# A fused attention and expert block: the first group rebuilt, with the next pair's h turned through DRAM

### Which function is being tuned?

```python
x = x + tanh(g_xattn[0]) * attention(ctx, ctx, layernorm(x))     # 128 keys, softmax, no projections
h = layernorm(x)
shared = relu(h @ up_w) ** 2 @ down_w                            # 512 -> 1024 -> 512
latent = h @ fc1_w                                               # 512 -> 256
routed = (latent @ expert_w) * sum(top2(h @ gate_w)) @ fc2_w   # 256 -> 256 -> 512
x = x + tanh(g_ffn[0]) * (layernorm(shared + routed) * ln_gamma + ln_beta)
```

### Which lines change?

In group 0 the order of the calls is new on every engine. TensorE transposes the two q behind the first and second up products, makes the scores behind the third, and the two attention products stand around the first latent product; the down products of the two batches alternate. Its transposes of h are gone: h of batches 2 and 3 takes the road through DRAM as in the later groups. VectorE makes both q before it makes the remainders of the output weights. GpSimd takes the remainders of v ahead of those of the down weights, and the reciprocal roots between them.

```diff
--- before.py
+++ after.py
@@ -322,9 +322,9 @@
             return (up_bank + [lat_bank])[UP_AT[j]]
 
         def exp_at(n, b):
-            return tok_bank[:, b * TOK:(b + 1) * TOK] if is_second(n) else down_bank[b][:, 0:TOK]
-
-        turned_h_bank = [tok_bank, ctx_bank]
+            return down_bank[b][:, 0:TOK]
+
+        turned_h_bank = tok_bank
         turned_half_bank = [latT_bank, up_bank[1]]
         turned_expert_bank = latT_bank
         out_w_bank = down_bank
@@ -398,7 +398,9 @@
                 sp.dma_start(h_scratch[b], normed[:, b, :]).then_inc(h_written[b], 16)
 
             def load_h_blocks(n, b):
-                sp.wait_ge(h_written[b], 16 * (n - 1))
+                sp.wait_ge(h_written[b], 16 * n)
+                if n == 1:
+                    sp.wait_ge(lo_ready["down0"], lo_done("down0"))
                 for a in range(BLOCKS):
                     sp.dma_start(h_blocks[quarter(a), b, :, :], blocks_of(h_scratch[b])[a]
                                  ).then_inc(h_blocks_loaded[b], 16)
@@ -465,6 +467,9 @@
             for b in range(PAIR):
                 load_ctx_blocks(2, b)
                 load_ctx(2, b)
+            for b in range(PAIR):
+                write_h(1, b)
+                load_h_blocks(1, b)
             for b in range(PAIR):
                 write_q(2, b)
             for b in range(PAIR):
@@ -583,14 +588,8 @@
 
             def transpose_h(n, b):
                 pe.wait_ge(h_ready, nth(n, b))
-
-                if b:
-                    pe.wait_ge(x1_ready, nth(n, b))
-                else:
-                    pe.wait_ge(qT_ready, nth(n, b) if is_first(n) else nth(n, b) + 1)
-                    if not is_first(n):
-                        pe.wait_ge(probs_lo_ready, nth_split(n, PAIR - 1))
-                transposed(turned_h_bank[b], normed[:, b, :], hT_made)
+                pe.wait_ge(qT_ready, nth(n, b))
+                transposed(turned_h_bank, normed[:, b, :], hT_made)
 
             def transpose_h_half(a):
 
@@ -689,9 +688,7 @@
 
             def down(g, b, j):
 
-                if j == 0 and is_first(g):
-                    pe.wait_ge(exp_ready, nth(g, b) + PAIR)
-                elif j == 0 and not is_last(g):
+                if j == 0 and not is_last(g):
                     pe.wait_ge(probs_lo_ready, nth_split(g, b) + PAIR)
                 elif j == 0:
                     pe.wait_ge(y_gamma_ready, nth(g, b) - PAIR)
@@ -714,29 +711,27 @@
 
                 g, n = 0, 1
                 up(g, 0)
+                transpose_q(n, 0)
                 up(g, 1)
+                transpose_q(n, 1)
                 up(g, 2)
-                transpose_q(n, 0)
+                scores(n, 0)
+                scores(n, 1)
                 up(g, 3)
-                transpose_q(n, 1)
-                scores(n, 0)
+                attend(n, 0)
                 latent(g, 0)
-                scores(n, 1)
+                attend(n, 1)
                 down(g, 0, 0)
                 latent(g, 1)
                 transpose_latent(g, 0)
+                down(g, 1, 0)
                 down(g, 0, 1)
-                attend(n, 0)
                 transpose_latent(g, 1)
+                down(g, 1, 1)
                 down(g, 0, 2)
-                attend(n, 1)
+                down(g, 1, 2)
                 down(g, 0, 3)
                 routed(g, 0)
-                down(g, 1, 0)
-                transpose_h(n, 0)
-                down(g, 1, 1)
-                transpose_h(n, 1)
-                down(g, 1, 2)
                 down(g, 1, 3)
                 routed(g, 1)
 
@@ -844,11 +839,6 @@
             def exponentials(n, b):
                 act.wait_ge(neg_max_ready, nth(n, b))
                 act.wait_ge(rstd_ready["x"], nth(n, b))
-                if is_second(n):
-
-                    act.wait_ge(qT_ready, nth(n, PAIR - 1))
-                    if b:
-                        act.wait_ge(probs_lo_ready, nth_split(n, b) - 1)
                 act.activation(exp_at(n, b), down_bank[b][:, 0:TOK], ACT.Exp, bias=neg_max[:, b, :], scale=rstd["x"][:, b, :],
                                accum_out=exp_sum[:, b, :]).then_inc(exp_ready, 1)
 
@@ -856,7 +846,7 @@
                 act.wait_ge(hT_made, nth(n, b))
                 if not is_first(n):
                     act.wait_ge(lat_made, nth(n, b) - PAIR)
-                copied(hT_hi[:, :, tokens(b)], chunks(turned_h_bank[b]),
+                copied(hT_hi[:, :, tokens(b)], chunks(turned_h_bank),
                        hT_hi_ready)
 
             def shifted_q(n, b):
@@ -961,29 +951,29 @@
                 g, n = 0, 1
                 relu(g, 0)
                 square(g, 0)
+                for b in range(PAIR):
+                    v_hi_part(n, b)
                 split_hi("down0")
-                v_hi_part(n, 0)
                 relu(g, 1)
                 square(g, 1)
                 split_hi("down1")
-                v_hi_part(n, 1)
                 relu(g, 2)
                 square(g, 2)
+                for b in range(PAIR):
+                    exponentials(n, b)
                 split_hi("down2")
                 relu(g, 3)
-                exponentials(n, 0)
                 square(g, 3)
                 scaled(g, 0)
-                exponentials(n, 1)
                 split_hi("down3")
+                latT_hi_part(g, 0)
                 scaled(g, 1)
-                latT_hi_part(g, 0)
+                scale_affine()
                 latT_hi_part(g, 1)
-                scale_affine()
                 for b in range(PAIR):
                     shifted_q(n + 1, b)
-                hT_hi_part(n, 0)
-                hT_hi_part(n, 1)
+                for b in range(PAIR):
+                    whole_hT_hi(n, b)
 
             def both(g):
                 n = g + 1
@@ -1118,11 +1108,11 @@
 
             def turn_h(n, b):
                 def turned_is_free():
-                    if n == 2:
+                    if n == 1:
                         dve.wait_ge(lo_ready["down1"], lo_done("down1"))
                     else:
                         dve.wait_ge(hT_lo_ready, nth(n, b) - PAIR)
-                turn_blocks(hT_whole[:, b, :, :], h_blocks[:, b, :, :], h_blocks_loaded[b], n - 1, n, b, hT_made, turned_is_free)
+                turn_blocks(hT_whole[:, b, :, :], h_blocks[:, b, :, :], h_blocks_loaded[b], n, n, b, hT_made, turned_is_free)
 
             def whole_hT_lo(n, b):
                 dve.wait_ge(hT_hi_ready, nth(n, b))
@@ -1198,12 +1188,11 @@
             def make_h(n, b):
                 dve.wait_ge(rstd_ready["x1"], nth(n, b))
                 x1, to = x1_whole(n, b), normed[:, b, :]
-                if is_first(n) or is_second(n):
+                if n < 2:
                     dve.wait_ge(qT_made, nth(n, b))
-                else:
-
-                    if n == 2:
-                        dve.wait_ge(hT_made, nth(n, b) - PAIR)
+                elif n == 2:
+                    dve.wait_ge(hT_made, nth(n, b) - PAIR)
+                if not is_first(n):
                     x1 = x1.rearrange("p (k a r) -> p k a r", k=KH, a=BLOCKS)
                     to = to.rearrange("p (a k r) -> p k a r", k=KH, a=BLOCKS)
                 dve.tensor_scalar(to, x1, moments["x1"][:, b, 0:1], rstd["x1"][:, b, :], ALU.subtract, ALU.mult
@@ -1211,7 +1200,7 @@
 
             def hT_lo_part(n, b):
                 dve.wait_ge(hT_hi_ready, nth(n, b))
-                rest(hT_lo[:, :, tokens(b)], chunks(turned_h_bank[b]),
+                rest(hT_lo[:, :, tokens(b)], chunks(turned_h_bank),
                      hT_hi[:, :, tokens(b)], hT_lo_ready)
 
             def make_h_half(a):
@@ -1289,37 +1278,37 @@
 
             def first_both():
                 g, n = 0, 1
-                make_q(n, 0)
+                square_lo_part(g, 0)
                 turn_ctx(n, 0)
-                square_lo_part(g, 0)
-                make_q(n, 1)
+                qT_part(n, 0)
                 turn_ctx(n, 1)
+                qT_part(n, 1)
                 square_lo_part(g, 1)
-                qT_part(n, 0)
                 shift_of_x(n + 1, 0)
+                score_max(n, 0)
+                score_max(n, 1)
                 square_lo_part(g, 2)
-                qT_part(n, 1)
-                score_max(n, 0)
+                make_probs(n, 0)
+                make_probs(n, 1)
+                add_attended(n, 0)
+                x1_stats(n, 0)
                 router_weight(g, 0)
-                make_probs(n, 0)
-                score_max(n, 1)
+                add_attended(n, 1)
+                make_h(n, 0)
                 square_lo_part(g, 3)
-                make_probs(n, 1)
+                x1_stats(n, 1)
                 router_weight(g, 1)
                 shift_of_x(n + 1, 1)
                 latT_lo_part(g, 0)
-                add_attended(n, 0)
-                x1_stats(n, 0)
-                latT_lo_part(g, 1)
-                add_attended(n, 1)
-                make_h(n, 0)
-                x1_stats(n, 1)
+                make_h(n, 1)
```

(23 more changed lines are left out.)

### What did one profiled run look like?

The page is one execution under the profiler, slowest core; times in us unless marked ns, Lnnn a source line. Parts: engine busy times, 40 slices in busy tenths (PEclk is TensorE's granted clock), DMA queues, the critical chain, the costliest instruction groups (busy, mean ns, idle before and its releaser), DMA issues.

```text
span 148.8 us, 2738 instructions
## 1 busy us (share of the span) xinstructions
PE 141.0 (95%) x916; PEld 127.0 (85%) x916; DVE 97.1 (65%) x237; ACT 67.1 (45%) x125; POOL 57.1 (38%) x67
## 2 busy tenths in 40 slices
PE   7998899999999999999999999999999999999960
PEld 7774599989788899999888999998788999988950
DVE  1878877958885795858866998588429722332523
ACT  5659699987451108744213068351221245640000
POOL 1238999999919804301163114314301100000101
PEclk9999999999999999999999999999999999999999
DMA  5999999937634521553356411113430131200202
GB/s 151 340 359 362 344 255 333 263 99 199 205 141 107 175 75 71 141 172 112 88 171 205 108 71 71 35 35 124 143 86 0 71 110 38 67 6 0 75 0 71
DMA packets 22769, 20.37 MB, mean 137 GB/s; under 512 B 5732, under 2 KB 17252, under 8 KB 22756
## 3 DMA queue, kind: packets, MB, share of 16 engines
q1 hardware_dynamic: 19348, 18.64, 40.2%
q10 hardware_dynamic: 2880, 1.05, 2.6%
q0 software_dynamic: 528, 0.52, 2.3%
HBM read 14.70 MB, written 4.98 MB: 132 GB/s over the span
## 4 chain that ended last, share of the span: by engine, by line
PE 81%; POOL 6%; DMA 5%; DVE 3%; ACT 1%; issue 1%; DVEq 0%
PE down_bank L509 12%; PE down_bank L511 12%; PE down_bank L510 12%; PE up_bank L511 6%; PE up_bank L510 6%; PE up_bank L509 6%; POOL up_lo L1434 6%; DMA fc_lo<-raw 5%; PE down_bank L546 4%; PE lat_bank L509 3%; PE lat_bank L510 3%; PE lat_bank L511 3%; PE up_bank L522 2%; PE latT_bank L511 1%; PE ctx_bank L516 1%; PE tok_bank L511 1%
## 5 line engine op out<-in xcount | busy, mean ns | idle before, releaser
L509 PE MATMUL up_bank<-hT_hi,up_hi 128*128 128x256 f32 x96 | 27.3, 284 | 0.4 <-DVE hT_lo L1062 0.4
L511 PE MATMUL up_bank<-hT_hi,up_lo 128*128 128x256 f32 x96 | 27.2, 283 | 0.0
L510 PE MATMUL up_bank<-hT_lo,up_hi 128*128 128x256 f32 x96 | 27.1, 283 | 0.0
L509 PE MATMUL down_bank<-down_hi,act_hi 128*128 128x512 f32 (+1 forms) x72 | 26.8, 372 | 0.0
L511 PE MATMUL down_bank<-down_hi,act_lo 128*128 128x512 f32 (+1 forms) x72 | 26.4, 366 | 0.0
L510 PE MATMUL down_bank<-down_lo,act_hi 128*128 128x512 f32 (+1 forms) x72 | 26.4, 366 | 0.0
L1444 POOL TENSOR_TENSOR rstd_y<-rstd_y,neg_half 128x1 f32<-128x1 f32 x8 | 4.4, 547 | 50.2 <-DVE rstd_y L1073 43.8
L1444 POOL TENSOR_TENSOR rstd_x<-rstd_x,neg_half 128x1 f32<-128x1 f32 x16 | 9.8, 639 | 27.0 <-DVE rstd_x L1073 17.9
L509 PEld LDWEIGHTS up_bank<-hT_hi,up_hi 128*128 128x128 f32 x96 | 18.4, 191 | 1.0 <-DVE hT_lo L1062 0.8
L510 PEld LDWEIGHTS up_bank<-hT_lo,up_hi 128*128 128x128 f32 x96 | 18.4, 191 | 0.2
L511 PEld LDWEIGHTS up_bank<-hT_hi,up_lo 128*128 128x128 f32 x96 | 18.4, 191 | 0.0
(11 more groups left out here) (182 smaller groups left out, 328.6 us busy)
## 6 DMA issues: line engine op xcount, KB each, us to landing
xs<-in_x_dram SPq DMA_DIRECT2D x8, 256.0 KB, 4.3
ctx<-in_ctx_dram SPq DMA_DIRECT2D x8, 256.0 KB, 3.3
raw<-in_L_ffn_up_w_dram SPq DMA_DIRECT2D x4, 512.0 KB, 7.6
raw<-in_L_ffn_down_w_dram SPq DMA_DIRECT2D x4, 512.0 KB, 6.5
out_dram<-xs SPq DMA_DIRECT2D x7, 256.0 KB, 2.0
raw<-in_L_ffn_fc_w_dram SPq DMA_DIRECT2D x2, 512.0 KB, 7.4
raw<-in_ctx_dram SPq DMA_DIRECT2D x16, 64.0 KB, 2.6
q_scratch<-raw SPq DMA_DIRECT2D x4, 256.0 KB, 2.3
```

The costliest lines, as they stand in the source:

```text
L509: pe.matmul(to, a_hi, b_hi, start=begins, stop=False)
L510: pe.matmul(to, a_hi, b_lo, start=False, stop=False)
L511: mm = pe.matmul(to, a_lo, b_hi, start=False, stop=ends)
```

### How long did it take before?

| | |
|---|---|
| median of three runs | 152.6 us (150.9 to 153.17) |
| the profiled execution, its own time | 150.66 us |
| its span in the trace | 148.8 us |
| TensorE busy | 141.0 us (95%) |
| VectorE busy | 97.1 us (65%) |
| ScalarE busy | 67.1 us (45%) |
| GpSimd busy | 57.1 us (38%) |
| share of TensorE in the chain that ended last | 81% |
| granted TensorE clock, mean | 0.999 |
| first product of the second group starts | 52.44 us |

### Faster or slower?

Change in run time: +1.6%.

The changed kernel took 154.37 us (median of six executions, 152.73 to 155.41) against 151.25 us for the kernel before (six, 150.79 to 153.17). The ratio is 1.0162, with a 95% interval of 1.0099 to 1.0225: slower, by more than the noise, and by about 1.6%. Beside other kernels on another occasion the same changed kernel had the ratio 1.0118 (1.0077 to 1.0159). Both say 1% to 2%, about 2 us. The ratios leave out executions more than 1.5% above the fastest of the same kernel, which medians and ranges keep.

What follows compares the result with a forecast made beforehand. The prediction took TensorE's nearly gapless queue, up to the second group's first product, as the bound: +2.0 us q wait, -0.9 us transposes, -0.3 us fc1 wait, or +0.8 us on 152.6 us, written as 153.2 us, range 151.0 to 155.4 us.

Steps and rivals of the forecast that it cites:

- the eight transposes: Group 0, TensorE: the transposes of h leave its queue, a gain of 0.9 us for two batches.
- The q transpose: Group 0, second q transpose behind the second up product: TensorE stands still about 2 us until VectorE's copy ends.
- the wait for fc1: First latent product: its 0.34 us wait for the transfer of fc1's remainder should vanish, counted as 0.3 us gained.
- The road of h: h through DRAM: turned and split at about 50 us, ahead of its use at about 53 us; given no time.
- a late h: Ahead of the second group: a round trip 3 us longer stops TensorE, 156.2 us; slower by over 2% had chance 0.08.
- The sum: Whole kernel: +2.0 - 0.9 - 0.3 = +0.8 us on 152.6 us, about 153.2 us.
- The down products in turns: Group 0: alternating the down products changes no product's length, and GpSimd's splits are there in time; no time given.

### Why was the prediction right about the range and wrong about what fills it?

**The main cause.** The change makes TensorE wait for VectorE in two places. In the first group (from the first up product of group 0 to that of group 1) the transpose of batch 3's q waits 1.9 us until VectorE has copied batch 2's q out of the bank. The transposes of h that left TensorE and the wait for the transfer of fc1's remainder that is gone give back 1.2 us of that, and the group takes 34.93 us where it took 34.24 us. In the second group (the next such stretch) VectorE is late, because it waited for h to come back from DRAM, and the group takes 32.01 to 32.22 us where it took 31.20 us. Together that is 1.5 us where TensorE's clock held. In half of the executions (eight of sixteen had a mean granted clock of 0.980 to 0.983) a third loss comes on top: the clock falls to half behind the wait, and the first group takes 1.53 us more (36.46 us against 34.93 us in two traces of the same kernel).

Undoing one of the two gives nothing that can be measured, as another wait takes its place. With the q copy early and h still going through DRAM, the kernel took 1.0122 of the time before (1.0015 to 1.0230), and TensorE waited 1.26 us at the attention product, most of it because VectorE had stood 1.09 us waiting for a transfer of x. With h turned by TensorE again and the copy late, it was 1.0110 (1.0034 to 1.0186): what the second group gained the first lost to the eight transposes. With both undone it was 1.0017 (0.9970 to 1.0063) over six executions; five more, at a mean granted clock of 0.977 to 0.986, took 153.76 to 158.06 us and aren't in that ratio. With the attention products later besides, it was 1.0001 (0.9950 to 1.0051). These intervals overlap in part. What carries the reading is the lengths of the two groups together: 65.44 us before, 66.94 us changed, 67.23 us with the copy early, 67.05 us with only h back on TensorE, and 66.23 us with the copy early, the attention later and h back, of which 0.57 us is a late transfer of fc1.

**The q transpose.** The prediction said that the second q transpose would wait about 2 us, until VectorE had worked off a remainder and a turn of the context. Measured: 1.90 us and 1.89 us in two traces. Right in place, reason and size.

**What is gained in the first group.** 0.9 us for the eight transposes and 0.34 us for the wait for fc1 were forecast. Where the clock held, the first group grew by 0.69 us; 1.9 - 0.9 - 0.3 is 0.7 us. Right. With the eight transposes put back alone the group was 0.92 us longer, so their price is right too.

**The road of h.** The prediction asked whether h, on its way through DRAM, is there in time for the second group's first product, found it turned and split at about 50 us, some 3 us ahead, and gave it no time. That step failed, in two ways.

The margin wasn't there. In the trace of the execution that held its clock (151.97 us) the remainder of h was complete at about 52.1 us for a product at 53.05 us, 0.9 us ahead, and with the q copy early and the attention products moved later TensorE did wait 0.52 us for it. The attention did come some 4.5 us earlier, where the prediction had 4 us (34.43 and 36.58 us against 38.93 and 41.27 us), but h of batch 3 was finished only 1.0 us earlier (44.67 us against 45.64 us). Between the two VectorE had other work in its order, and its two normalizations took 1.33 and 1.66 us where they had taken 0.54 and 0.55 us.

And the product isn't what the road hurts first. VectorE executes in order, stands at the turn of h for 4.3 us, and has the whole end of the group behind it: the output of batch 0, four turns, the output of batch 1. The piece that frees the bank for the second scores came 3.1 us into the second group before the change and 6.1 us into it after. The road costs 0.8 us to 1.0 us in the second group of the changed kernel, about what the transposes had cost TensorE in the first, and 1.7 us (32.88 us against 31.19 us) where the first group is shorter.

**The way in which the time would end on the other side.** The prediction named a late h, at 156.2 us, through a halt ahead of the second group. The culprit was the right one and the mechanism the wrong one. In the changed kernel TensorE's first product didn't wait; what came late was everything that VectorE does after h.

**The clock.** The prediction had no term for it. It counted the 2 us of idleness and nothing behind it, though in its trace the kernel before ran at a granted clock of 1.00 from 0 to 148 us with no wait beyond 0.38 us from 18 us on.

**The sum.** 152.6 us and 0.8 us are 153.4 us, not the 153.2 us written. That the time came out within 1.2 us of the forecast is partly luck: the starting point, a median of three runs, lies 1.35 us above the 151.25 us of the six executions that the change is measured against. From 151.25 us the forecast 0.8 us would have led to 152.05 us. The measured 154.37 us is 2.3 us beyond that, and the road (0.8 to 1.0 us) and the clock (1.5 us, in the executions where it fell) make up the difference. By the ratios the loss was 1.8 us and 2.5 us, two to three times the one forecast.

**The down products in turns.** Given no time, and no time shows: with them in place and the late q copy, the early attention and the road of h all undone the ratio was 1.0001 (0.9950 to 1.0051).

### What carries over to other kernels?

When work moves off a saturated engine onto a second one, ask not only whether its product is ready in time, but what stands behind it in the second engine's order, and who needs that. A load or turn at which an engine waits should stand behind all that could be done meanwhile; no run here moved it, so what that would give is open.

Where taking one wait away gives nothing, undo the next candidate both with and without it: against the changed kernel's 1.0118 each undoing alone gave at most 0.1% and the two together 1.0%, with intervals wide enough that the lengths of the groups have to confirm it. And a wait on TensorE can cost more than its length, if the engine ran without a gap before.

### What did the runs show of the hardware that was not expected?

The clock of TensorE fell to half behind a single wait of 1.9 us in a stretch that was otherwise dense, came back about 3.5 us later (the products started every 0.21 us until 30.46 us), and did so in some executions of a kernel and not in others. Four traces have such a wait, of 1.88 to 1.92 us; the clock fell in two of them. Behind waits of up to 1.26 us it never fell in these traces.

VectorE's normalization of h took far longer where GpSimd was working on tensors of 128x512 at the same time. In the kernel before, VectorE's timeline:

```profile
42.76 0.54 DVE L1209 TENSOR_SCALAR normed<-xs,moments_x,rstd_x 128x512 f32<-128x512 f32 x1
...
45.09 0.55 DVE L1209 TENSOR_SCALAR normed<-xs,moments_x,rstd_x 128x512 f32<-128x512 f32 x1 [0.54 <-POOL rstd_x L1444]
```

In the changed kernel (154.13 us), the same two and GpSimd beside them:

```profile
40.18 1.33 DVE L1198 TENSOR_SCALAR normed<-xs,moments_x,rstd_x 128x512 f32<-128x512 f32 x1
...
43.82 3.99 POOL L1425 TENSOR_TENSOR down_lo<-raw,down_hi 128x512 fp32r<-128x512 f32 x3
44.98 1.67 DVE L1198 TENSOR_SCALAR normed<-xs,moments_x,rstd_x 128x512 f32<-128x512 f32 x1
```

Before, GpSimd was through with its splits by 40.7 us. In the new order it still has three pieces to split at 43.82 us, and the normalization, with which h's way through DRAM begins, takes 1.1 us more. The new layout in which h is written, for the road through DRAM, isn't the reason. With h turned by TensorE and written as before, but GpSimd's splits where the change puts them, the two took 1.33 and 1.66 us. In the kernel before, the later groups write h in that layout in 0.55 us, but for one at 102.67 us, which had an addition of GpSimd's beside it (from 102.61 us) and took 1.51 us. And in the kernel with the early q copy and h turned by TensorE the first of the two began just as a split had ended:

```profile
39.90 0.54 DVE L1200 TENSOR_SCALAR normed<-xs,moments_x,rstd_x 128x512 f32<-128x512 f32 x1
```

```profile
38.56 1.29 POOL L1425 TENSOR_TENSOR down_lo<-raw,down_hi 128x512 fp32r<-128x512 f32 x1
```

It took 0.54 us, and the second one of that trace, beside the next splits, 1.54 us. No run was made for this alone, but over the nine traces it holds without exception: of 54 such normalizations the 24 with GpSimd at work on a tensor of 128x512 beside them took 1.32 to 1.67 us, and the other 30 took 0.54 or 0.55 us. The Trainium skill, "GPSIMD Engine Reference", section "1. Specifications", says that GpSimd shares its SBUF interfaces with VectorE, with contention for VectorE's instructions in a 2-port mode or with two SBUF inputs; the rows agree with such a contention, 0.54 us against 1.67 us, and don't show which mode the instruction ran in.
